# Staging of the VO weights through two buffers instead of four, with the first value product issued chunk by chunk

### What does this kernel compute?

```python
def attn(x, Q, K, VO):
    xq = einsum('btd,rd->btr', x, Q)
    xk = einsum('bue,re->bur', x, K)
    scores = einsum('btr,bur->btu', xq, xk) / sqrt(dim)
    attn = softmax(scores, axis=2)
    return einsum('btu,bue->bte', attn, x @ VO)

def ffn(x, weight):
    w_scale = mean(abs(weight)) + EPS
    w_quant = clip(round(weight / w_scale), -1, 1)
    a_scale = max(abs(x), axis=-1, keepdims=True) + EPS
    a_quant = round(clip(x / a_scale * 127.0, -128.0, 127.0))
    y = einsum('bsi,oi->bso', a_quant, w_quant)
    return y * (w_scale * a_scale / 127.0)

x = x + attn(layernorm(x), Q, K, VO)
x = x + ffn(layernorm(x), ffn_weight)
```

### Which lines change?

VO now goes through `wstg0` and `wstg1` alone, each used four times, with the semaphores of those two buffers. For tile 0 the value product is emitted as 16 separate matmuls, each waiting only for the VO chunk that it reads; for the other tiles it remains as two groups of 8 matmuls, each waiting for four chunks. The order of the operations on every engine is the same.

```diff
         def emit_vo_chunk(j):
-            b = j % 4
-            stg = [wstg[0], wstg[1], hb[0], hb[1]][b]
-            wtok = [["wstg0"], ["wstg1"], ["hb0_0", "hb0_1"], ["hb1_0", "hb1_1"]][b]
+            stg = wstg[j % 2]
+            wtok = [f"wstg{j % 2}"]
             def ldvo(e, j=j, stg=stg):
                 return e.dma_start(out=stg[:], in_=vo[128 * j:128 * (j + 1), :])
-            S.emit("sync", ldvo, writes=wtok, sem=["dw0", "dw1", "dv0", "dv1"][b], dma=True)
+            S.emit("sync", ldvo, writes=wtok, sem=f"dw{j % 2}", dma=True)
 ...
         def p1_mm(i):
             par = i % 2
-            for half in range(2):
+            if i == 0:
+                for j in range(DC):
+                    for eh in range(2):
+                        def vmm1(e, j=j, eh=eh, par=par):
+                            return e.matmul(
+                                ps_a[eh], xnT[par][:, 128 * j:128 * j + 128],
+                                VOc[:, 1024 * j + 512 * eh:1024 * j + 512 * eh + 512],
+                                start=(j == 0), stop=(j == DC - 1))
+                        S.emit("tensor", vmm1, reads=[f"xnT{par}", f"VOc{j}"],
+                               writes=["ps_a0", "ps_a1"])
+            for half in range(2) if i > 0 else ():
                 def vmm(e, par=par, half=half):
```

### Where does the old version spend its time?

One profiled execution on the slowest core, in us unless ns is written; L12 is line 12 of the kernel. 1 busy time (PEld: TensorE's weight loads), 2 busy tenths in 40 slices (PEclk: granted clock), 3 DMA queues, 4 the chain that ended last, 5 costly groups with the idle time before them and its releaser, 6 DMA issues.

```text
span 718.6 us, 9671 instructions; the slowest of 8 cores (709.5 to 718.6 us)
## 1 busy us (share of the span) xinstructions
PE 567.2 (79%) x3284; PEld 275.5 (38%) x3284; DVE 511.4 (71%) x828; ACT 255.3 (36%) x487; POOL 9.3 (1%) x22
## 2 busy tenths in 40 slices
PE   1099998767786889898788898797998987888903
PEld 0055554334343334444343344343443343343401
DVE  3244443556655028889898888898898898898893
ACT  1244765332332514414414324224235144144100
POOL 0000000000000000000000000000000000000000
PEclk9999999988897997999998999998999999989956
DMA  3732664322333000100101101001001001000000
GB/s 103 248 118 88 199 213 146 89 89 88 118 107 128 1 30 1 59 23 37 59 1 60 37 22 60 29 30 60 30 30 60 29 30 60 30 31 30 0 30 30
DMA packets 12881, 47.29 MB, mean 66 GB/s; under 512 B 1440, under 2 KB 1440, under 8 KB 12832
## 3 DMA queue, kind: packets, MB, share of 16 engines
q1 hardware_dynamic: 10528, 38.28, 16.5%
q0 software_dynamic: 2304, 8.39, 2.9%
HBM read 38.27 MB, written 8.39 MB: 65 GB/s over the span
## 4 chain that ended last, share of the span: by engine, by line
DVE 41%; PE 36%; issue 10%; DMA 8%; ACT 2%; DVEq 1%; SPq 1%; POOL 0%; ACTq 0%; POOLq 0%
DVE sbuf_s L591 13%; PE ps_a L475 13%; PE ps_a L310 11%; DVE cbuf L587 8%; DMA wstg<-ww 5%; DVE hb L511 3%; DVE st L549 2%; PE ps_kq L622 2%; PE ps_t L294 2%; DMA hb<-vo 2%; DVE sbuf_s L582 2%; PE ps_t L461 2%; DVE aq L287 2%; PE ps_kq L326 2%; DVE outb L639 2%
## 5 line engine op out<-in xcount | busy, mean ns | idle before, releaser
L475 PE MATMUL ps_a<-V,PT 128*128 128x512 bf16 x1024 | 241.3, 393 | 2.0 <-ACT PT L466 2.0
L475 PEld LDWEIGHTS ps_a<-V,PT 128*128 128x128 bf16 x1024 | 101.5, 101 | 120.4 <-issue 16.8
L591 DVE TENSOR_TENSOR sbuf_s<-sbuf_s,cbuf 128x1024 f32<-128x1024 f32 x112 | 137.2, 1225 | 12.0 <-DVE cbuf L587 0.5
L310 PE MATMUL ps_a<-VOc,xnT 128*128 128x512 bf16 x512 | 130.1, 412 | 1.6 <-ACT xkT L333 1.5
L587 DVE TENSOR_SCALAR cbuf<-sbuf_s 128x1024 f32<-128x1024 f32 x112 | 77.7, 694 | 12.3 <-DVE sbuf_s L591 0.5
L466 ACT COPY PT<-ps_t 128x1024 bf16<-128x1024 bf16 x64 | 64.4, 1012 | 58.3 <-PE ps_t L461 58.3
L611 ACT COPY aqT<-ps_t 128x512 bf16<-128x512 bf16 x32 | 17.2, 589 | 185.8 <-PE ps_t L605 185.8
L310 PEld LDWEIGHTS ps_a<-VOc,xnT 128*128 128x128 bf16 x512 | 52.5, 106 | 66.5 <-issue 21.7
L622 PE MATMUL ps_kq<-wqT,aqT 128*128 128x512 bf16 x256 | 67.1, 422 | 9.7 <-ACT aqT L611 9.7
L320 ACT CAST V<-ps_a 128x512 bf16<-128x512 f32 x64 | 34.4, 589 | 78.0 <-PE ps_a L310 78.0
L287 DVE TENSOR_SCALAR aq<-xstg,st 128x1024 bf16<-128x1024 f32 x32 | 25.9, 810 | 45.8 <-ACT st L278 29.4
(11 more groups left out here) (84 smaller groups left out, 463.2 us busy)
## 6 DMA issues: line engine op xcount, KB each, us to landing
xstg<-xb SPq DMA_DIRECT2D x32, 512.0 KB, 3.9
wstg<-ww SPq DMA_DIRECT2D x16, 512.0 KB, 4.8
xres<-xb SPq DMA_DIRECT2D x16, 512.0 KB, 3.4
y<-outb POOLq DMA_DIRECT2D x16, 512.0 KB, 2.9
wstg<-vo SPq DMA_DIRECT2D x4, 512.0 KB, 6.7
hb<-vo SPq DMA_DIRECT2D x4, 512.0 KB, 7.5
xres<-qw SPq DMA_DIRECT2D x1, 256.0 KB, 4.2
xres<-kw SPq DMA_DIRECT2D x1, 256.0 KB, 4.9
```

What stands on the lines that cost most here:

```text
L310: last = e.matmul(ps_a[eh], xnT[par][:, 128 * j:128 * j + 128], VOc[:, 1024 * j + 512 * eh:1024 * j + 512 * eh + 512], start=(j == 0), sto ...
L475: last = e.matmul(ps_a[eh], PT[:, 128 * kb:128 * kb + 128], V[:, 1024 * kb + 512 * eh:1024 * kb + 512 * eh + 512], start=(kb == 0), stop=( ...
L591: S.emit("vector", lambda e: e.tensor_tensor(out=sbuf_s[:], in0=sbuf_s[:], in1=cbuf[:], op=OP.subtract), reads=["s_a", "s_b", "cbuf"], wri ...
```

### How fast was the old version?

| what | value |
|---|---|
| time, median of 2 runs | 721.04 us (719.87 to 722.21) |
| the profiled execution's own time | 720.09 us |
| its span, slowest core (core 5) | 718.6 us |
| spans of the 8 cores | 709.5 to 718.6 us |
| mean granted TensorE clock of the cores | 0.908 to 0.916 of full speed |
| TensorE matmul busy | 567.2 us, 79% of the span |
| VectorE busy | 511.4 us, 71% |
| ScalarE busy | 255.3 us, 36% |
| moved from HBM / to HBM | 38.27 MB / 8.39 MB, 65 GB/s over the span |

### What was expected?

The prediction took the kernel around the change to be bound by VO's arrival. Three rounds of 5.5 us after a first pair at 22 us put chunk 7 5 us later: 721.0 + 5 = 726 us; predicted 725.5, range 722 to 730.

### Faster or slower?

Slower: a run takes 0.79% more time than it did.

The changed kernel takes 725.33 us (median) against 720.24 us of the kernel before on the same chip: the ratio is 1.0079, with a 95% interval of 1.0052 to 1.0106 (it is estimated from the single executions; the quotient of the two medians is 1.0071). That is 0.8% slower, clear of the noise and far inside 2%. In the profiled execution (727.62 us, span 725.9 us on its slowest core, core 5) the spans of the eight cores run from 714.6 to 725.9 us; their mean is 719.9 us against 714.2 us before, 5.6 us more.

A forecast was written before the change was run, and what follows sets the result against it.

The forecast's parts named there:

- The finer waits release nothing: First value product, tile 0: its 16 single matmuls stand behind tile 1's transposes on TensorE, so the finer waits count as zero.
- With four loads in flight the DMA engines are full: VO loading before the change: DMA share 1.00 at 328 GB/s, 1.6 us for a chunk of 0.524 MB.
- A round of two loads: VO staging with two buffers: 4.3 us landing, 0.7 odd cast, 0.5 issue and semaphores, 5.5 us a round.
- The 0.5: Estimated us for issue and semaphores in each round of two VO loads.
- the 4.3: Estimated us for two VO loads in flight, between 4.8 of the ww loads and 3.3 of two chunks at full rate.
- the 3.3 of the estimate: Us for two VO chunks at the full DMA rate, the lower of two figures around the 4.3 us landing estimate.
- The engines run dry between pairs: VO loading with two buffers: a chunk loads only after the chunk two before is cast, leaving the DMA engines idle between.
- The first pair lands earlier: First two VO loads: fewer loads share the rate, so chunk 1's cast starts at an estimated 22 us instead of 24.1.
- Nothing later absorbs it: After chunk 7's cast, at 38.5 us instead of 33.5: every tile follows from it, so the whole kernel takes 5 us longer.
- The way to over 2% slower: VO loads keep 7.5 us landing: three rounds of 8.7 us, chunk 7 at 50, time 738 us; chance of over 2% slower 0.04.

### Why was the prediction right?

The main cause of the measured outcome (725.33 us against 720.24, ratio 1.0079) is that two staging buffers bring in VO at 2.7 us a chunk where four bring it at 1.65 us, at a point of the kernel where every engine waits for the last chunk. In the profiled executions the last cast starts 5.6 us later in the mean of the cores, and the mean span is 5.6 us longer (4.3 to 5.0 us over all executions). With three buffers the kernel took 1.0021 times the time of before and the cast came 2.3 us later; with eight, 0.9998 and no sooner than with four. Two buffers without the finer waits took 1.0101 (1.0053 to 1.0148), the finer waits without the two buffers 0.9998 (0.998 to 1.0017).

- *The finer waits release nothing, since TensorE's list has the transposes of tile 1 in front, and these hang on the cast of chunk 7.* Right: with these waits as the only change nothing moved, and in the changed kernel the product still starts 2.4 us after the last cast starts. It was right for less than the whole reason. With the product put ahead of those transposes it did run under the loads, and the time was still 1.0072 times that of before, because the product of tile 0 had been hiding the preparation of tile 2: a chain over three engines in which TensorE then idled 2.70 us on the slowest core, followed by a product that took 5.2 us in the mean of the cores instead of 3.6.
- *With four loads in flight the DMA engines are full, at 328 GB/s or 1.6 us a chunk.* Right: the casts came 1.65 us apart, and eight loads in flight gave 1.73 us, 326 GB/s at a busy share of 1.01, with landing times of up to 13.8 us. The Trainium skill, page "HBM Reference", section "Specifications (TRN2)", puts a core's share at about 358 GB/s when both cores of a memory domain stream; the 328 and 326 GB/s of these traces, with all eight cores loading, lie 8 to 9% below it.
- *A round of two loads takes 4.3 us of landing, 0.7 of cast and 0.5 of issue and semaphores, 5.5 us.* The sum was right: 16.2 us for three rounds in the mean of the cores, 5.4 us each. Its parts were a little off in opposite directions on core 5, where a round took 5.3 us: the landing was 4.4 us, issue included, the cast 0.7, and the semaphores 0.1 to 0.2. The 0.5 was too much, since the 4.3, taken from times that run from issue to landing, already held the issue. (Two chunks at the full rate are 3.2 us, not the 3.3 of the estimate; nothing hangs on it.)
- *The engines run dry between pairs.* Right, with a busy share of the DMA engines of 0.59 to 0.69 from 20 to 35 us on core 5. What the prediction didn't separate is how. With two loads in flight but no cast before the next load the share rose only to 0.83 and the kernel took 1.0032 times the time of before (1.002 to 1.0044): 2.3 us of the loss stayed by the time, 4.0 of 5.6 us by the place of the last cast in one profiled execution. So the cast in the ring and the two loads at a time both cost, and which costs more is open. A load that has the engines nearly to itself lands in 3.4 us (the residual loads of the later tiles), twice the 1.6 us that its bytes need at the full rate, so two can't be expected to fill them when they are issued nearly together; this is argued from the two figures and was not tested. The Trainium skill, page "DMA: Bandwidth & Descriptors", section "Anatomy of one DMA — SWDGE (gpsimd) path", fits a DMA issued from GpSimd as a fixed 2.0 us or so plus bytes at 436 GB/s, which by that page would be an estimated 3.2 us for 512 KB. These loads are issued from SyncE, and the 3.4 us agree with it. How much of a landing is fixed was not measured by itself here.
- *The first pair lands earlier, since fewer loads share the rate.* Right in direction, and by luck in size. On core 5 the first odd cast came at 22.24 us, where 22 was forecast, and chunk 7 at 38.04 against 38.5. But 0.6 us of that gain lay ahead of all VO loads (the normalisation of tile 0 already started at 13.25 us instead of 13.81), and in the mean of the cores the first odd cast came 0.7 us earlier, not the forecast 2.1. There this error and another cancel in part: three rounds took 6.3 us longer than before, where the forecast from core 5 had 7.2.
- *Nothing later absorbs it.* Right in the main: in the profiled executions chunk 7 and the mean span moved by the same amount, within 0.3 us, in all seven kernels that were compared with the one before. Over all executions the mean span grew by about 1 us less than that (0.8 us with three buffers, 4.8 with two and nothing else changed), and whether that is scatter or something absorbs it isn't shown.
- *The way to over 2% slower: a load keeps its landing time of 7.5 us with two in flight.* It didn't happen: the landing time fell to 4.0 us with two in flight and rose to 13.8 us with eight, so it had been mostly queueing behind other loads.

### What carries over to other kernels?

The landing time in the DMA issues of a profile is not the price of a load while several are in flight; ask first whether the DMA share is near 1.00, and if it is, divide the bytes by the rate that the same window shows. Before fewer staging buffers are taken for a stream that bounds a stage, count the round of one buffer, landing plus cast plus waits, over the number of buffers: 5.4 us over two is 2.7 us a chunk, and anything above the 1.65 us of the full engines is lost. The round isn't a constant, as a landing grows with the loads in flight: with three buffers 5.4 us would give 1.8 us a chunk, and 1.97 was measured. A wait for less is worth nothing while something that hangs on the last piece stands ahead of it in the same engine's list; and when that is moved away, look for the work that the old delay was hiding before counting the gain.

### What did the runs show of the hardware?

The busy share of the DMA engines doesn't tell the rate. With eight loads in flight the share was 0.99 at 255 GB/s from 20 to 25 us and 1.01 at 326 GB/s in the five microseconds behind them, on the same core. All cores load at that time, and the cores may be taking turns at what they share; no run isolated that, so it stays open.

The same 16 matmuls of a value product took 5.8 us on core 5 (4.6 to 6.2 us on others) as the first long work after 19 to 24 us of idle TensorE and 3.62 us in the tiles behind it, with a granted clock of 1.00 in the records in both places. When the first product was moved ahead and ran in pairs of matmuls as the chunks came, on its slowest core each pair took 1.01 us (a pair of the 16 in 3.62 us makes 0.45), with gaps of 0.5 to 2.8 us between them and the same granted clock, and the next product took 5.2 us in the mean of the cores, as much as the first had taken in the changed kernel (5.2). The cost was handed on, not removed. What causes it no run here isolates.

One profiled execution can't carry differences of 1 to 2 us. Even the mean span of the eight cores varies by about 1 us between executions: with three staging buffers it was 2.1 us longer than before between the profiled executions and 0.8 us longer over ten. Single cores' spans moved by anything from 2.7 us less to 14.4 us more between the kernel before and the changed one, while the cast of chunk 7 moved by 2.4 to 8.8 us.
